# Moving casts, a distance table and a layer norm between the units of a feed-forward part

### Which function is being tuned?

```python
def ffn(x, W_in, b_in, W_gate, b_gate, W1, b1, W2, b2, W_out, b_out):
    t = (x @ W_in + b_in).reshape(B * S, -1)
    probs = softmax(t @ W_gate + b_gate)               # 8 experts
    topv, topi = top_k(probs, 2); topv = topv / sum(topv)
    route = zeros_like(probs).at[rows, topi].set(topv)
    mid = relu(einsum('nd,edh->neh', t, W1) + b1)      # 512 hidden
    eout = einsum('neh,ehd->ned', mid, W2) + b2
    return einsum('ne,ned->nd', route, eout) @ W_out + b_out
def attn(x, ...):
    a_k = rel_emb[clip(abs(r[None, :] - r[:, None]), 0, 16)]
    scores = einsum('bhqd,bhkd->bhqk', q, k) * a_k     # then causal mask
    return (softmax(scores / sqrt(hd)) @ v) @ Wo + bo
x = x + 0.5 * ffn(layernorm(x), ...)
x = x + attn(layernorm(x), ...)
x = x + 0.5 * ffn(layernorm(x), ...)
```

### What was edited?

Four pieces of work move in the order of the first feed-forward part. Units are written (part, chunk, unit).

- The second chunk's casts of the hidden input to high (ScalarE) and low (VectorE) go from the head and the end of unit (1, 0, 6) to the head of unit (1, 0, 7).
- The distance table `dve_band` no longer follows the second chunk's layer norm at 3 steps a part, to be finished in (1, 0, 6). It takes one step a part in (1, 0, 4) to (1, 0, 6) and goes on at one step a part in (1, 1, 4) to (1, 1, 7), where it is finished.
- Attention's layer norm of the first half begins in (1, 1, 1) at 2 steps a part, where it began in (1, 1, 2) at 4.
- Attention's transposed input of the first half goes to bank 7 where it went to bank 5, and its two reads go from behind unit (1, 1, 3) to behind (1, 1, 4).

```diff
-                    if c == 0 and e == 6:
+                    if (n, c, e) in ((1, 0, 7), (2, 0, 6)):
                         act_ffn_hidden_hi(act, n, 1)
...
-                        if e == 3:
+                        if e == 4:
                             attn_act_input(act, 0)
...
+            table = dve_band(dve)
...
                         if (c, e) == (0, 2):
                             dve.wait_ge(s_x[1], 16)
-                            small = one_after_another(dve_layer_norm(dve, *CHUNKS[n][1], f["xn_ready"]), dve_band(dve))
+                            small = dve_layer_norm(dve, *CHUNKS[n][1], f["xn_ready"])
                         if (c, e) == (0, 6):
                             dve_ffn_hidden(dve, 1, 1)
+                        if (c, e) == (0, 4):
+                            small = table
                         if (c, e) == (0, 7):
+                            dve_ffn_hidden_lo(dve, 1, 1)
                             dve_ffn_gate(dve, 1, 1)
                             small = route_weights(dve, 1, 1)
-                        if (c, e) == (1, 2):
+                        if (c, e) == (1, 1):
 
                             dve.wait_ge(f["added"], EXPERTS)
-                            small, pace = dve_layer_norm(dve, 0, TPC, a["xn_ready"]), 4
+                            small = dve_layer_norm(dve, 0, TPC, a["xn_ready"])
+                        if (c, e) == (1, 4):
+                            small = table
+                        if small is table:
+                            pace = 1
+                        elif (c, e) in ((1, 1), (1, 2)):
+                            pace = 2
...
-                    if (n, c, e) in ((1, 0, 1), (1, 0, 6), (1, 1, 0), (1, 1, 2), (2, 0, 3), (2, 1, 1)):
+                    if (n, c, e) in ((1, 0, 1), (1, 0, 3), (1, 1, 0), (1, 1, 2), (1, 1, 7), (2, 0, 3), (2, 1, 1)):
                         finish(small)
...
-                    if c == 0 and e == 6:
+                    if (n, c, e) == (2, 0, 6):
                         dve_ffn_hidden_lo(dve, n, 1)
                     if (n, c) == (1, 1):
-                        if e == 3:
+                        if e == 4:
                             attn_dve_input(dve, 0)
...
-        ATTN_INPUT_BANK = (5, 6)
+        ATTN_INPUT_BANK = (7, 6)
```

More of the change, by code:

```diff
@@ L9 @@
 from contextlib import ExitStack
-from itertools import chain as one_after_another
 import concourse.bass as bass
```

### Where does the old version spend its time?

The page is one execution under the profiler, slowest core; times in us unless marked ns, Lnnn a source line. Parts: engine busy times, 40 slices in busy tenths (PEclk is TensorE's granted clock), DMA queues, the critical chain, the costliest instruction groups (busy, mean ns, idle before and its releaser), DMA issues.

```text
span 309.0 us, 7756 instructions; the slowest of 8 cores (304.3 to 309.0 us)
## 1 busy us (share of the span) xinstructions
PE 269.1 (87%) x3010; PEld 191.8 (62%) x3010; DVE 226.8 (73%) x680; ACT 195.7 (63%) x359; POOL 105.7 (34%) x125
## 2 busy tenths in 40 slices
PE   0599998879998899957689998999999999698795
PEld 0277676567685666723456565665666688597694
DVE  4247999979869979997866687769687047758675
ACT  2249997457999799544544445545656676375682
POOL 6322020000022015655999744332333033133441
PEclk9999999979999999995999999999999999799999
DMA  7993000000000000000000000000000000000000
GB/s 141 243 297 123 1 3 2 0 2 1 2 2 0 3 0 2 3 0 0 1 2 3 2 0 3 2 2 1 2 2 2 2 3 0 3 0 2 19 2 17
DMA packets 3219, 6.94 MB, mean 22 GB/s; under 512 B 240, under 2 KB 1904, under 8 KB 3184
## 3 DMA queue, kind: packets, MB, share of 16 engines
q1 hardware_dynamic: 3184, 6.45, 7.7%
HBM read 6.19 MB, written 0.26 MB: 21 GB/s over the span
## 4 chain that ended last, share of the span: by engine, by line
PE 43%; DVE 28%; ACT 14%; issue 6%; DMA 4%; POOL 3%; SPq 1%; ACTq 0%; DVEq 0%; POOLq 0%
PE PS L1185 8%; DVE mid_lo L671 7%; ACT shared L568 7%; ACT mid_hi L571 5%; PE PS L1167 4%; DMA stage_km<-w 4%; DVE X L681 3%; PE PS L1170 3%; PE PS L1141 3%; PE PS L459 2%; PE PS L462 2%; PE PS L461 2%; PE PS L443 2%; PE PS L445 2%; PE PS L444 2%
## 5 line engine op out<-in xcount | busy, mean ns | idle before, releaser
L568 ACT ACTIVATE shared<-PS,par 128x512 f32<-128x512 f32 (+1 forms) x128 | 72.3, 590 | 13.6 <-PE PS L445 10.5
L459 PE MATMUL PS<-weights,mid_hi 128*128 128x128 bf16 x384 | 68.4, 222 | 11.0 <-DVE mid_lo L671 6.0
L1233 ACT ACTIVATE PT<-PS 128x512 f32<-128x512 f32 x80 | 47.7, 598 | 44.6 <-PE PS L1167 22.1
L462 PE MATMUL PS<-weights,mid_lo 128*128 128x128 bf16 x384 | 68.4, 222 | 0.0
L461 PE MATMUL PS<-weights,mid_hi 128*128 128x128 bf16 x384 | 68.4, 222 | 0.0
L671 DVE TENSOR_TENSOR mid_lo<-shared,mid_hi 128x512 bf16<-128x512 f32 x80 | 59.3, 753 | 10.4 <-ACT mid_hi L571 9.7
L459 PEld LDWEIGHTS PS<-weights,mid_hi 128*128 128x128 bf16 x384 | 38.1, 99 | 15.8 <-issue 9.2
L571 ACT ACTIVATE mid_hi<-PS,par 128x512 bf16<-128x512 f32 x64 | 46.0, 718 | 0.0
L443 PE MATMUL PS<-t_hi,weights 128*128 128x512 bf16 (+1 forms) x128 | 42.6, 332 | 0.1
L444 PE MATMUL PS<-t_lo,weights 128*128 128x512 bf16 (+1 forms) x128 | 42.2, 330 | 0.0
L445 PE MATMUL PS<-t_hi,weights 128*128 128x512 bf16 (+1 forms) x128 | 42.1, 329 | 0.0
(11 more groups left out here) (147 smaller groups left out, 473.5 us busy)
## 6 DMA issues: line engine op xcount, KB each, us to landing
stage_km<-w SPq DMA_DIRECT2D x8, 512.0 KB, 13.1
par<-p SPq DMA_DIRECT2D x1, 904.5 KB, 12.4
X<-x SPq DMA_DIRECT2D x2, 256.0 KB, 7.4
c<-k SPq DMA_DIRECT2D x1, 297.0 KB, 5.0
out<-X SPq DMA_DIRECT2D x2, 128.0 KB, 1.9
par<-p SPq DMA_DIRECT2D x1, 236.5 KB, 5.2
```

What stands on the lines that cost most here:

```text
L459: pe.matmul(o, m_h, w2_hi[:, e, ht, :], start=(ht == 0 and t == 0), stop=False, skip_group_check=True)
L462: ins = pe.matmul(o, m_l, w2_hi[:, e, ht, :], start=False, stop=(ht == HT - 1), skip_group_check=True)
L568: act.activation(units_of(n, c, q, ht, ht + 1)[:, 0, :], bank[ht][:, 0:width], ACT.Relu, bias=b1[:, HT * e + ht:HT * e + ht + 1]).then_inc ...
L1233: act.activation(PT[:, i % RING, :, :], bank[4 + i % 2].rearrange("p (j q) -> p j q", j=4), ACT.Exp).then_inc(a["exp_done"], 1)
```

### What were the times without the change?

| | |
|---|---|
| time, median of 3 runs | 310.5 us (310.39 to 310.76) |
| profiled execution: its time, its span | 310.81 us, 309.0 us |
| spans of the 8 cores | 304.3 to 309.0 us |
| busy PE / DVE / ACT / POOL | 87% / 73% / 63% / 34% of the span |
| chain that ended last | PE 43%, DVE 28%, ACT 14%, issue 6% |

### What happened to the run time?

The kernel now needs 2.8% less time.

The changed kernel takes 301.75 us (301.61 to 301.84), against 310.54 us (310.39 to 310.76) for the kernel before: a ratio of 0.9722, 95% interval 0.9707 to 0.9736, or 8.8 us less. The profiled execution took 301.84 us, its span is 300.0 us on core 0.

A forecast was written before the change was run, and what follows sets the result against it. It took the kernel, towards the first chunk's end, to be bound by VectorE's order of work, with ScalarE hanging on it. 4.0 + 1.5 - 0.9 = 4.6 us less gives 305.9 us, range 303.2 to 308.2 us.

The forecast's parts named there:

- the wait that it named as the reason of TensorE's stop: Head of unit 6, first chunk: ScalarE waits 5.91 us for hidden input, up products lie uncollected, TensorE stops for 2.26 us.
- The term that was mis-sized: the first chunk: Towards the first chunk's end: 0.90 + 0.92 + 1.34 + 1.36 = 4.5 us can come back, 4.0 counted.
- the table's work: VectorE's full units, first chunk: about 14 table operations leave, at 0.29 us some 4 us.
- the lower clock: Behind TensorE's stop at unit 6, first chunk: the next 4 us have mean clock 0.66, costing another 1.36 us.
- The second chunk: Second chunk: the 1.3 us wait for bank 5 goes and the layer norm lies in two units, 1.5 us together.
- The table's price there: Second chunk's last two units: some 6 moved table operations, 1.7 us of work, about half on the path, cost 0.9 us.
- The danger that was named: Second chunk's last two units: table costs twice its time, holds up projections, 3.5 us; ends about 312 us; slower 0.05.

### Why was the prediction wrong?

The forecast was 4.6 us less, 305.9 us with a range of 303.2 to 308.2 us. The kernel became 8.8 us faster (310.54 to 301.75 us), outside the range. The direction was right, the sum was half, and the wait that it named as the reason of TensorE's stop was not the reason.

**The main cause is that the distance table left VectorE's full units in the first chunk.** With the table put back there and all else as changed, the kernel took 308.06 us, and the time between the additions of the first chunk's unit 1 and unit 7 was 44.12 us, against 44.31 us in the kernel before and 37.01 us in the changed one. With the casts put back alone it took 303.68 us, and this stage 38.41 us. So the table's spread alone takes 44.31 - 38.41 = 5.9 us out of the first chunk, the casts' move alone 0.2 us in the median core, and both together 7.3 us: behind the spread the casts are worth another 1.4 us. The trace of before shows the reason. In the 31.71 us from the additions of unit 1 to those of unit 5 (core 5) VectorE was idle for 2.64 us in all, and the table's steps held it for 8.17 us, summed from each step's start to the start of what followed. In the changed kernel the twelve steps that remain hold it for 3.30 of 23.37 us (core 3), one behind each difference, while TensorE is busy throughout:

```profile
40.00:64.00 24.00, 24.00 (x268) 18.61 (x266) 23.74 (x58) 21.01 (x36) 2.27 (x2) 1.00 0.01 2
```

This is the window from 40 to 64 us of the changed kernel's core 3 (length, busy TensorE, weight loads, VectorE, ScalarE, GpSimd, clock); before, on core 5, TensorE was busy 20.81 us of it. Over the whole of this stage, on core 5 of either kernel, VectorE's busy time falls from 39.40 to 34.62 us and its idle time from 4.94 to 2.38 us: 4.8 us less work and 2.6 us less waiting.

**The step that failed: which wait stopped TensorE.** The prediction had it that ScalarE, waiting 5.91 us for the hidden input, left the up products of unit 6 uncollected, that TensorE stopped for 2.26 us for that reason, and that evicting in that time would bring it back. With the casts moved and the table put back, ScalarE evicted unit 6 without that wait, and TensorE stopped for the same 2.26 us on every core. It went on 0.10 us behind VectorE's read of the hidden input, in that run as in the kernel before, since this input lies in the PSUM bank of the next down product. What made that read late was VectorE's load, the table first of all: with the table spread, and the casts in either place, the stop is gone. ScalarE's wait was mostly a consequence too: with the table spread and the casts in their old place it was 1.39 to 2.32 us.

**The term that was mis-sized: the first chunk.** The prediction added TensorE's idle time and its clock loss in 48 to 56 us and 60 to 68 us, 4.5 us, and took 4.0 us. It left out what lies between and beside: 1.19 us of idle time in 56 to 60 us (busy 2.81 of 4 us), 0.18 us in 40 to 48 us (7.82 of 8 us), and a clock of 0.91 in 68 to 72 us, 0.36 us. All together that is 4.5 + 1.19 + 0.18 + 0.36 = 6.2 us, and the measured gain is 7.3 us; the other 1.1 us lie in time that the profile counts as busy, and these traces do not say where. It also priced the table's work at 0.29 us for each of 14 steps, 4 us; what VectorE was freed of is 8.17 - 3.30 = 4.9 us, and with that went most of its 2.6 us of waiting for ScalarE.

**The term that was no cost of its own: the lower clock.** The prediction added 1.36 us for TensorE's lower clock behind the stop. In the kernel before, the clock fell on seven cores and stayed at 1.00 on core 3, behind the same stop of 2.26 us, and the time from the additions of unit 4 to those of unit 5 was the same. Core 3, then core 5:

```profile
64.61:72.92 8.31, 6.43 (x74) 5.04 (x75) 5.66 (x12) 6.50 (x12) 0.00 (x0) 1.00 0.01 2
```

```profile
63.46:71.77 8.31, 6.43 (x62) 5.75 (x63) 5.67 (x13) 6.06 (x11) 0.00 (x0) 0.79 0.01 2
```

VectorE waited 2.64 us for ScalarE in it (core 5), whose evictions of unit 6 began late. So here the wait of 5.91 us had a price, and the lower clock added nothing to it. With the casts moved and the table put back, ScalarE was early, and the clock showed. Core 2, then core 3 of that run:

```profile
64.15:68.91 4.76, 2.88 (x51) 2.91 (x51) 4.76 (x12) 3.16 (x6) 0.00 (x0) 1.00 0.01 3
```

```profile
59.14:65.52 6.38, 4.50 (x51) 4.53 (x51) 4.78 (x11) 3.16 (x6) 0.00 (x0) 0.73 0.01 3
```

The next unit took 7.56 us there for 5.83 us in the kernel before. So the casts' move alone brought some 0.2 us on six cores, and 1.8 and 2.1 us on the two whose clock stayed at 1.00.

**The second chunk.** For the other bank and the earlier layer norm the prediction had 1.5 us. Together they brought more: 45.60 us in the kernel before, 42.68 us with the moves and no table in this chunk, 2.9 us; with the table in it they were worth 45.32 - 43.47 = 1.85 us. Undoing them brought back two stops of TensorE, of 1.34 us for the bank and of 0.68 us for the low cast. These runs do not tell the two moves apart, nor why the chunk with both undone is no longer with the table (45.32 us) than without it (45.60 us).

**The table's price there** was put at 0.9 us. It is 0.8 us (43.47 against 42.69 us with the second half of the table left out): right in size and wrong in place. The prediction put it into the last two units, where VectorE has no gap. The twelve steps that were left fill units 4 to 6, one behind each difference, so unit 7 has none, although the change was described as going on to it. The price lies in unit 4 (5.16 against 4.33 us), where VectorE's four steps stand before the low cast of attention's input and TensorE then waits 0.59 us for that cast; from there to the last additions it is 20.26 us with the table and 20.30 us without. Behind that wait TensorE shows none there that its profile names, with two more projections in each unit (busy 19.82 of 20.26 us): it bounds these units, and VectorE, though full, does not. The danger that was named, some 312 us from the table in the last units, did not come.

### What carries over to other kernels?

Where one engine is full over several units, count what that engine would be rid of over the whole stretch, rather than add up the idle time of the others in a few windows, and then look at what bounds the stretch next. A long wait on the way to a stop need not be its cause: look for the instruction that ends just before the stopped engine goes on, and at who still holds the bank. Price a lower clock only where its engine sets the pace: here it cost nothing in the kernel before, and 1.6 us once ScalarE was early. Work that nobody waits for soon can go in one step at a time; here it cost nothing in the units that TensorE bounds, and 0.8 us where it stood in front of a cast that TensorE waits for.

### What did the runs show of the hardware?

VectorE steps that each wait for the step before them cost more apiece than a step with other work behind it. Timeline of the kernel before, core 5:

```profile
51.66 1.17 DVE L801 SCALAR_TENSOR_TENSOR A<-c,rel_diff,A 128x144 f32<-128x144 f32 x3
52.75 0.68 DVE L671 TENSOR_TENSOR mid_lo<-shared,mid_hi 128x512 bf16<-128x512 f32 x1
```

Three steps hold the engine for 52.75 - 51.66 = 1.09 us. In the changed kernel one step, followed by a difference that does not need it, holds it for 0.28 us:

```profile
97.44 0.36 DVE L810 SCALAR_TENSOR_TENSOR A<-c,rel_diff,A 128x144 f32<-128x144 f32 x1
97.72 0.68 DVE L670 TENSOR_TENSOR mid_lo<-shared,mid_hi 128x512 bf16<-128x512 f32 x1
```

If the last of the three costs the same 0.28 us, the two before it cost 0.40 us each. This is an estimate from these rows.

VectorE's operations with two inputs in SBUF can take longer while GpSimd works. In the changed kernel, core 0, GpSimd builds keys from 106.41 us on:

```profile
107.19 0.74 DVE L928 SCALAR_TENSOR_TENSOR QF<-pr_hi,c,PS 128x512 bf16<-128x512 bf16 x1
...
108.92 1.12 DVE L817 TENSOR_TENSOR m<-m,msk 128x128 f32<-128x128 f32 x1
109.97 1.52 DVE L670 TENSOR_TENSOR mid_lo<-shared,mid_hi 128x512 bf16<-128x512 f32 x1
...
106.41 4.53 POOL L954 TENSOR_TENSOR stage_km<-Kfull,c 128x512 bf16<-128x512 bf16 x4 [18.20 <-DVE Kfull L937]
```

The table's product took 1.12 us there and 0.29 us in the kernel before, where GpSimd was idle, and a difference 1.52 us for 0.68 us; the projection beside them, with one of its inputs in PSUM, kept its 0.74 us. The Trainium skill's GPSIMD Engine Reference, section Specifications, says that GpSimd's SBUF interfaces are shared with VectorE and contend with its instructions that have two SBUF inputs. The trace agrees, with these numbers, though not every such operation is longer: beside GpSimd's next four products, from 115.78 us on, two differences kept 0.68 us and a third took 1.52 us. So part of VectorE's busy time in these units is the lengthening, and its busy share says less there.

TensorE's clock fell after most of the stops of 2.26 us, not after all. In the kernel before, after the stop of 2.26 us on core 5, the granted clock of the next 4 us was 0.66, between the two levels of 1.2 and 2.4 GHz; on core 3, after the same stop, it stayed at 1.00. With the table put back it stayed at 1.00 on two of the eight cores. In the changed kernel, without the stop, it is 1.00 in the same stretch. Where the clock fell and TensorE set the pace, a stretch of 4.76 us took 6.38 us.
